# Two heads' maxima subtracted side by side, the last two elements routed one by one, and the loads and fillers around them reordered

### What is the reference?

```python
x = x + attention0(layernorm(x), ctx, ctx)          # one head, padded pairs masked, scale 1/16
x = x + experts0(layernorm(x))                      # 8 experts, 1024 wide, the best one per token, gelu
q, k, v = layernorm(x) @ Wq.T + bq, ctx @ Wk.T + bk, ctx @ Wv.T + bv   # 16 heads of 16
x = x + softmax(q @ k.T / 4) @ v @ Wo.T + bo
x = x + experts1(layernorm(x))                      # 8 experts, two per token, 140 slots each, relu
```

### What does the change do?

The first attention's contexts are loaded ahead of the first two experts' weights. The last two elements are routed one by one (two routes of one element each, with a rank bank of their own), and ranks and places of earlier pairs are computed earlier in their turn. The fillers between the stages change places: values of elements 3, 4 and 7 go elsewhere, and the multiplications without a reader ahead of the first experts go. The second attention begins after the keys of element 6 have been read out, runs ten heads ahead for the first element in place of twelve, and takes the first eight maxima before other work of VectorE. The split maxima are written twice, into rows 0 to 23 and 32 to 55, and a subtraction reads 32 rows in place of 128; from the fourth element on, the subtractions of two heads are issued together, one from each group of rows, into four banks used in turn. Scores use two banks throughout (three before, from the fourth element on), and bank 7 takes what bank 3 held (the second half's maxima, gate logits and ranks), with waits to match.

```diff
-    JOB_BANKS = {("v", 0): (6, 7), ("v", 1): (6, 7), ("k", 0): (0, 1), ("k", 1): (2, 3), ("v", 2): (0, 1), ("v", 3): (2, 3),
-                 ("v", 4): (0, 1), ("v", 5): (0, 1), ("v", 6): (2, 3), ("v", 7): (0, 1), ("k", 6): (2, 3), ("k", 7): (2, 3)}
+    JOB_BANKS = {("v", 0): (6, 7), ("v", 1): (6, 7), ("k", 0): (0, 1), ("k", 1): (2, 3), ("v", 2): (4, 5), ("v", 3): (4, 5),
+                 ("v", 4): (2, 3), ("v", 5): (0, 1), ("v", 6): (2, 3), ("k", 6): (0, 1), ("k", 7): (2, 3), ("v", 7): (4, 4)}
+    ROUTES = [(0, 2), (2, 4), (4, 6), (6, 7), (7, 8)]
...
@@ -244,8 +245,19 @@
             return bank[6 + o if b in SLOT_KEYS else JOB_BANKS["k", b][o]]
+        def route(r):
+            a, b = ROUTES[r]
+            return a // 2, a % 2, b - a
+        RANK_BANK = (7, 7, 7, 7, 6)
+        def step_at(r, n):
+            return 7 * r + n if r < 3 else 21 + (4 * (r - 3) + n if n < 5 else 4 + 3 * (r - 3) + n)
...
-        TWO_BANKS = 3 * NH
+        PAIRED = 3
         def score_bank(n):
-            return n % 2 if n < TWO_BANKS else (n - TWO_BANKS + 2) % 3
...
+            return n % 2
+        def exp_bank(b, h):
+            return (4, 5, 2, 3)[h % 4] if b >= PAIRED else 4 + h % 2
+        AHEAD, FIRST_AHEAD = 12, 10
...
-        MAXB = (7, 3)
+        MAXB = (7, 7)
...
-            empty_slots(0)
-            for u in range(2):
-                load_expert(0, u, u)
-            for b in range(B):
-                if b + 4 < B:
-                    sp.wait_ge(S["o_ps"], b + 1)
-                    load_ctx(b + 4)
-                if b == 5:
-                    empty_slots(1)
+            for b in range(4):
+                sp.wait_ge(S["o_ps"], b + 1)
+                load_ctx(b + 4)
+                if b == 0:
+                    empty_slots(0)
+                elif b > 1:
+                    load_expert(0, b - 2, b - 2)
+            empty_slots(1)
...
-                store_keys(b)
+            store_keys(4)
             for u in range(2):
                 sp.wait_ge(F[0][f"added{u}"], 32 * (NE // 2))
             for n, (a, b) in enumerate(((0, 2), (2, B))):
                 sp.dma_start(gone[:, a:b], acc[0][a * T:b * T, :].rearrange("(b t) d -> t b d", t=T)).then_inc(S[f"x2_in{n}"], 16)
+            store_keys(5)
             store_queries(0)
...
             step(pool.memset(pick_f[:], 0.0))
-            for part in range(3):
+            for row in (0, HPC, 2 * HPC, HW, HW + HPC, HW + 2 * HPC):
                 last = pool.affine_select(out=pick_f[:], in_=pick_f[:], compare_op=ALU.not_equal, fill=-1.0,
-                                        base=-HPC * part, pattern=[[-1, HPC]], channel_multiplier=1)
-                if part < 2:
+                                        base=-row, pattern=[[-1, HPC]], channel_multiplier=1)
...
-                part = [mparts[g][:, r * HPC:(r + 1) * HPC] for r in range(3)]
+                def twice(ap):
+                    return ap.unsqueeze(1).to_broadcast([T, 2, HPC])
+                rows = mparts[g][:, 0:2 * HW].rearrange("p (k c) -> p k c", k=2)
+                part = [rows[:, :, r * HPC:(r + 1) * HPC] for r in range(3)]
                 pool.wait_ge(S["h_max"], b * NH + (g + 1) * HPC)
-                hop(pool.tensor_copy(part[0], hmax[g][:]), 1)
-                pool.tensor_tensor(part[1], hmax[g][:], part[0], ALU.subtract)
-                hop(pool.tensor_tensor(hrest[:], hmax[g][:], part[0], ALU.subtract), 2)
-                pool.tensor_tensor(part[2], hrest[:], part[1], ALU.subtract).then_inc(S["m_parts"], 1)
+                hop(pool.tensor_copy(part[0], twice(hmax[g][:])), 1)
+                pool.tensor_tensor(part[1], twice(hmax[g][:]), part[0], ALU.subtract)
+                hop(pool.tensor_tensor(hrest[:], hmax[g][:], mparts[g][:, 0:HPC], ALU.subtract), 2)
+                pool.tensor_tensor(part[2], twice(hrest[:]), part[1], ALU.subtract).then_inc(S["m_parts"], 1)
             for b in range(B - 2):
...
-            def gate_ranks(p):
-                pe.wait_ge(R[0]["hot"], p + 1)
-                if p:
-                    pe.wait_ge(R[0]["step"], HOPS * (p - 1) + 6)
-                dst = bank[7][0:T, 0:2 * NE].rearrange("p (u e) -> p u e", u=2)
-                mm(dst, tri[:], hots[:, p, 1:3], start=True, stop=False)
+            def gate_ranks(r):
+                p, first, n = route(r)
+                pe.wait_ge(R[0]["hot"], r + 1)
+                if 0 < r < 4:
+                    pe.wait_ge(R[0]["step"], step_at(r - 1, 6))
+                dst = bank[RANK_BANK[r]][0:T, first * NE:(first + n) * NE].rearrange("p (u e) -> p u e", u=n)
+                mm(dst, tri[:], hots[:, p, first + 1:first + 1 + n], start=True, stop=False)
                 for q in range(p):
-                    mm(dst, ones[:], hsum[:, q].unsqueeze(1).to_broadcast([T, 2, NE]), start=False, stop=False)
-                mm(dst, ones[:], hots[:, p, 0:2], start=False, stop=True).then_inc(R[0]["rank"], 1)
+                    mm(dst, ones[:], hsum[:, q].unsqueeze(1).to_broadcast([T, n, NE]), start=False, stop=False)
+                mm(dst, ones[:], hots[:, p, first:first + n], start=False, stop=True).then_inc(R[0]["rank"], 1)
...
+                if b > 3 and b % 2 == 0:
+                    gate_ranks(b // 2 - 2)
                 mix(b)
                 if b + 2 < B:
                     tokens_turn(b + 2)
                 if b:
                     gate_turn(b - 1)
-                if b > 3 and b % 2 == 0:
-                    gate_ranks(b // 2 - 2)
                 project(b)
+                if b == B - 1:
+                    gate_ranks(2)
                 if b:
                     gate_logits(b - 1)
-            gate_ranks(PAIRS - 2)
             pe.wait_ge(S["wk_in"], 16)
             pe.wait_ge(S["s_exp"], B)
             keys(0, 0)
-            keys(0, 1)
             gate_turn(B - 1)
+            keys_step(0, 1, 0)
+            gate_logits(B - 1)
+            gate_ranks(3)
+            keys_step(0, 1, 1).then_inc(S["k_ps"], 1)
+            gate_ranks(4)
             pe.wait_ge(S["x1"], B)
-            job_banks("k", 1)
-            keys_step(1, 0, 0)
-            gate_logits(B - 1)
-            keys_step(1, 0, 1).then_inc(S["k_ps"], 1)
+            keys(1, 0)
             keys(1, 1)
-            gate_ranks(PAIRS - 1)
+            values(2)
             pe.wait_ge(R[0]["seen"], PAIRS)
-            pe.wait_ge(R[0]["step"], HOPS * (PAIRS - 1) + 6)
+            pe.wait_ge(R[0]["step"], step_at(4, 6))
             for q in range(PAIRS):
                 last = mm(bank[7][0:T, 0:NE], ones[:], hsum[:, q], start=(q == 0), stop=(q == PAIRS - 1))
             last.then_inc(R[0]["rank"], 1)
-            for b in (2, 3, 4):
-                values(b)
-            keep_clock(16, 5)
-            pe.wait_ge(S["v_sb"], 2 * 5)
-            pe.wait_ge(S["part_r"], 2)
+            values_pair(3)
+            pe.wait_ge(S["part_r"], 1)
...
+                    values_last(3)
+                    pe.wait_ge(S["part_r"], 2)
+                    pe.wait_ge(S["v_sb"], 2 * 4 - 1)
...
+            values(4)
+            for c in range(DC):
+                last = mm(bank[5][0:T, 0:D], bvT[:, c, :], wT[:, WO, c, :], start=(c == 0), stop=(c == 1))
+            last.then_inc(S["bo_ps"], 1)
...
-                if n == TWO_BANKS:
-                    pe.wait_ge(S["part_r"], PARTS)
...
+                if g == 0 and b > 1:
+                    pe.wait_ge(R[1]["step"], (b - 2) * HOPS2 + 6)
+                elif g == 1 and b:
+                    pe.wait_ge(S["x3"], b)
                 mm(bank[MAXB[g]][:, 0:T], mparts[g][:], ident16[:], start=True, stop=True).then_inc(S["m_ps"], 1)
...
             def head_scoresT(b, u, h):
                 g, j = h // HPC, h % HPC
                 if j == 0:
                     pe.wait_ge(S["m_sb"], DC * b + g + 1)
-                if not (isinstance(b, int) and b == 0 and h < 2):
+                if b == 0 and h == 0:
+                    pe.wait_ge(S["v_sb"], 2 * B)
+                elif b == 0 and h == 1:
+                    pe.wait_ge(S["part_r"], nth_split("q", 1))
+                else:
                     pe.wait_ge(S["h_exp"], b * NH + h - 1)
-                dst = bank[4 + h % 2][0:KP, 0:KT * T]
-                mm(dst.rearrange("p (k t) -> p k t", t=T), pick[:, j, :], mT[g][:].unsqueeze(1).to_broadcast([P, KT, T]),
-                   start=True, stop=False)
+                pick_max(b, h, slice(0, HW))
+                keys_product(b, u, h)
+            def pick_max(b, h, rows):
+                g, j = h // HPC, h % HPC
+                mm(bank[exp_bank(b, h)][0:KP, 0:KT * T].rearrange("p (k t) -> p k t", t=T), pick[rows, j, :],
+                   mT[g][rows].unsqueeze(1).to_broadcast([rows.stop - rows.start, KT, T]), start=True, stop=False)
+            def keys_product(b, u, h):
+                g, j = h // HPC, h % HPC
                 for k in range(KT):
```

(184 more changed lines are left out.)

85 lines of the change are left out of this document (27 added, 58 removed).

### What did one profiled run look like?

The page is one execution under the profiler, slowest core; times in us unless marked ns, Lnnn a source line. Parts: engine busy times, 40 slices in busy tenths (PEclk is TensorE's granted clock), DMA queues, the critical chain, the costliest instruction groups (busy, mean ns, idle before and its releaser), DMA issues.

```text
span 423.6 us, 8841 instructions
## 1 busy us (share of the span) xinstructions
PE 387.4 (91%) x3324; PEld 328.7 (78%) x3324; DVE 183.5 (43%) x585; ACT 178.0 (42%) x487; POOL 133.9 (32%) x310
## 2 busy tenths in 40 slices
PE   7998889999999999688998999999998979999990
PEld 4766667799999999464687888787876669999990
DVE  5356555331222221177886787677662201112100
ACT  1433335434333333145365666565664013344330
POOL 3643433001111111122441533543354301323432
PEclk9999999999999999899999999999999989999996
DMA  7999301555596999324987858696400016888811
GB/s 255 370 408 378 100 22 49 155 185 210 186 269 223 269 249 215 105 71 139 342 193 158 193 131 183 154 258 153 120 9 9 12 43 220 294 273 294 256 22 14
DMA packets 34315, 76.12 MB, mean 180 GB/s; under 512 B 10899, under 2 KB 22429, under 8 KB 30046
## 3 DMA queue, kind: packets, MB, share of 16 engines
q1 hardware_dynamic: 30398, 70.42, 55.2%
q0 software_dynamic: 3712, 4.73, 4.8%
q10 hardware_dynamic: 160, 0.37, 0.3%
HBM read 61.81 MB, written 14.93 MB: 181 GB/s over the span
## 4 chain that ended last, share of the span: by engine, by line
PE 70%; DMA 8%; DVE 6%; SPq 5%; ACT 3%; issue 3%; POOL 3%; POOLq 0%; ACTq 0%; DVEq 0%
PE bank L901 16%; PE bank L911 16%; PE bank L1063 5%; PE bank L1034 5%; PE bank L1048 4%; PE bank L779 4%; DMA ctx<-in_ctx_rows 4%; PE bank L1051 4%; DVE head_max L1793 2%; PE bank L706 2%; PE bank L1081 2%; PE bank L762 2%; PE bank L929 2%; SPq L289 2%; DMA slot_tokens<-xpair,pos 2%
## 5 line engine op out<-in xcount | busy, mean ns | idle before, releaser
L901 PE MATMUL bank<-queries_rest,w 128*128 128x168 f32 (+1 forms) x512 | 73.8, 300 | 1.4 <-DVE queries_rest L1614 1.4
L901 PEld LDWEIGHTS bank<-queries_rest,w 128*128 128x128 f32 x512 | 70.1, 195 | 1.6 <-issue 1.6
L1383 ACT ACTIVATE probsT<-bank 125x336 f32<-125x336 f32 x128 | 56.4, 449 | 33.7 <-PE bank L1051 31.8
L911 PE MATMUL bank<-query_split,w 128*128 128x168 f32 (+1 forms) x512 | 69.9, 295 | 0.0
L1793 DVE TENSOR_REDUCE head_max<-bank 112x1 f32<-112x375 f32 x128 | 65.9, 540 | 9.2 <-PE bank L1034 8.8
L911 PEld LDWEIGHTS bank<-query_split,w 128*128 128x128 f32 x512 | 68.2, 190 | 2.0
L1300 ACT ACTIVATE query_split<-bank,small 128x168 f32<-128x168 f32 (+1 forms) x128 | 42.8, 385 | 43.8 <-PE bank L901 43.5
L1626 DVE TENSOR_SCALAR xpair<-bank,slot_meta 84x256 f32<-84x256 f32 (+1 forms) x32 | 13.9, 475 | 91.2 <-PE bank L929 91.2
L1034 PE MATMUL bank<-key_stack,query_stack 128*112 128x375 bf16 x128 | 42.5, 339 | 2.8 <-DVE head_max L1793 2.5
L1051 PEld LDWEIGHTS bank<-query_stack,key_stack 128*125 128x125 bf16 x384 | 42.2, 137 | 2.5
L519 POOL DMA_INDIRECT expert_rows<-xpair,slot_ids x16 | 15.0, 940 | 87.9 <-DVE xpair L1626 85.5
(11 more groups left out here) (199 smaller groups left out, 549.0 us busy)
## 6 DMA issues: line engine op xcount, KB each, us to landing
w<-in_L_up SPq DMA_DIRECT2D x16, 1024.0 KB, 5.5
w<-in_L_down SPq DMA_DIRECT2D x16, 1024.0 KB, 6.1
key_stack<-key_parts SPq DMA_DIRECT2D x32, 281.2 KB, 4.9
key_parts<-key_split SPq DMA_DIRECT2D x8, 562.5 KB, 6.2
ctx<-in_ctx_rows SPq DMA_DIRECT2D x8, 384.0 KB, 10.4
key_stack<-key_parts SPq DMA_DIRECT2D x16, 187.5 KB, 4.9
query_stack<-query_parts SPq DMA_DIRECT2D x32, 84.0 KB, 3.9
ctxT<-in_ctx_cols SPq DMA_DIRECT2D x1, 1500.0 KB, 16.0
```

Of the source, the lines that this page charges most:

```text
L901: last = mm(bank[1 + q][:, r * CAPS[k]:(r + 1) * CAPS[k]], w1[u][:, c, f * P:(f + 1) * P], xsT[k][u][:, c, :], start=(c == 0), stop=(c == 1))
L911: last = mm(bank[5][:, d * CAPS[k]:(d + 1) * CAPS[k]], w2[u][:, f, d * P:(d + 1) * P], hT[k][:, f, :], start=(f == 0), stop=(f == FC - 1))
L1383: nc.scalar.activation(probsT[i % (2 * QUAD)][:], bank[4 + i % 2][0:KP, 0:KT * T], ACT.Exp, scale=1.0 / HD ** 0.5).then_inc(S["h_exp"], 1)
```

### How long did it take before?

| | before |
|---|---|
| time, median of 3 runs | 429.67 us (426.94 to 430.18) |
| profiled execution | 425.22 us, span 423.6 us |
| TensorE multiplying | 387.4 us, 91% of the span |
| VectorE, ScalarE, GpSimd busy | 183.5, 178.0, 133.9 us |
| chain that ended last | TensorE 70%, DMA 8%, VectorE 6%, ScalarE 3% |
| subtracting the maxima (L1048) | 128 multiplications, 40.6 us |
| maxima (L1793) | 128 reductions of 540 ns, 65.9 us |

### Did it help?

Change in run time: +2.3%.

The change made the kernel slower: 438.42 us (median of 5 runs, 435.43 to 447.09) against 427.73 us of the kernel before (median of 5, 425.18 to 430.18). The ratio is 1.0228, 95% interval 1.0164 to 1.0291.

A forecast was written before the change was run, and what follows sets the result against it. TensorE, carrying the chain of waits for most of the span, was taken to set the end. Gains of 2.5 + 4.0 + 1.0 + 4.5 = 12.0 us took 429.67 to 417.5 us, 412 to 424 in 8 of 10 cases.

The forecast's parts named there:

- Side by side they save 8 x 0.14 = 1.12 us per element: Second attention, fourth element on: paired subtractions in different row groups save 5.6 us in five elements, 4.5 us after give-back.
- I take 2.5 of these 3.7 us: First attention: TensorE's waits of 1.00, 1.48 and 1.23 us shrink by loading contexts first, counting and placing two steps earlier.
- The 4.0 us at the first experts: First experts: dropping 3.19 us of idle multiplications, moving values behind the first turn and routing the last element singly save 4.0 us.
- The 1.0 us at the second attention: Second attention's start: first subtraction after eight maxima instead of twelve saves 1.0 us, though VectorE does the displaced work later.
- Two score banks in place of three give something back: Second attention, fourth element on: two score banks return part of the pairs' 5.6 us, leaving 4.5 us.
- The slow outcome that the prediction named: Seven late elements: pairs run serially, bank 7 and two score banks cost 2 us each: 436 us; slower by over 1%: 0.05.

### Why was the prediction wrong?

The prediction was 417.5 us, a gain of 12.0 us on the 429.67 us then known, in four terms: 2.5 us in the first attention, 4.0 at the first experts, 1.0 at the start of the second attention and 4.5 from subtracting two heads side by side. Measured was a loss of 2.28%, about 9.7 us.

**The main cause is the subtraction on 32 rows.** With all subtractions put back on 128 rows, and otherwise only the split maxima written once in place of twice, the kernel took 427.38 us (ratio to the kernel before 1.0032) in place of 438.42 us (1.0228, and 1.0248 when measured again): 1.96% of the time before, about 8.4 us. With 32 rows for the pairs alone the ratio was 1.0103, so about 3.0 us of it are the pairs and about 5.3 us the single subtractions of the first three elements. At one mean clock, 0.972 to 0.973, the spans are about 426.5 us with 128 rows everywhere, 429 us with the pairs alone on 32 rows and 437 us for the change, so a lower clock isn't the reason.

The trace shows how. Between products of 128 rows, a 32-row product ends about 0.14 us later than one of 128 rows would (0.28 us of the chain in place of 0.14), and the 128-row products behind it are late by another 0.14 us (0.31 in place of 0.17 us). Before the change, the weights of such a product were loaded ahead of it (from 287.86 us for a product that starts at 287.91 us, while another still ran). On 32 rows the load starts only together with its product (both at 296.95 us), and so does the load of the 128-row product behind it (both at 297.24 us); a load takes 0.13 us. The Trainium skill has a rule for this in "TensorEngine Tiling (Array Packing)", Key Properties: "Changing tiling mode (not just tile) drains the TensorE". The trace agrees, with 0.14 us each way.

**The step that failed: "Side by side they save 8 x 0.14 = 1.12 us per element".** The step took it that of two subtractions in different row groups one costs nothing, and put the change from 128 rows to 32 and back at nothing. They do run side by side: a pair takes 0.35 us in the records, two of 128 rows 0.45 us. But the 0.14 us a pair saves is spent on entering 32 rows, and leaving costs another 0.14 us, so a pair is 0.14 us dearer than two plain subtractions: 8 x 0.14 = 1.12 us per element lost, in place of won. Part of it goes into waits that were there: an element with pairs takes 15.6 us on 32 rows and 15.0 us on 128, and about 3.0 us of 5 x 1.12 = 5.6 us reach the end. The prediction also counted five elements only; the change makes the single subtractions of the first three read 32 rows too, where nothing runs beside them. By the chain that is up to 48 x 0.28 = 13.4 us, of which 5 to 8 us reached the end. Why not more isn't shown; with 128 rows TensorE was busy only 2.66 of 4 us in the first element (208 to 212 us), so there were waits to hide in.

The trace of before held a sign of it. Behind the value products, which write 17 columns each, four side by side in strips of 32, the next score product took 0.30 us of the chain in place of 0.16 us:

```profile
293.32 0.70 PE bank L1063 x24
294.02 0.30 PE bank L1034
```

**"I take 2.5 of these 3.7 us" in the first attention: a loss as the change stands.** The prediction counted three waits of TensorE there, 3.7 us together, and expected most of them back from loading the contexts first and counting and placing earlier. It saw that contexts would no longer queue behind 4 MB of weights, but not that the second expert's weights, now issued at 36.2 us behind the contexts, would still be moving when the first scatter is issued: from 46 to 51 us the DMA engines were 0.50 busy, against 0.09 before. The scatter's landing took 4.79 us in place of 2.58 us, TensorE waited 3.24 us in place of 1.48 us, and the granted clock was 0.50, its lower level of 1.2 GHz, from 51 to 56 us. With the old order of the loads put back, on a kernel without pairs, the ratio went from 0.9953 to 0.9849, about 4.4 us, and the clock stayed whole through that stretch. Loading the contexts first bought nothing: with the old order the products that read the fifth context start at 40.01 us, with the new one at 39.96 us. The rest of the term holds: with the old order the last output product of the first attention comes 1.3 us earlier than before (58.77 against 60.08 us). The Trainium skill, "TensorE: Matmul & The Clock Gate", Part 1, tells of this clock that it falls when TensorE stands still and returns with activity; in this stretch the trace agrees, since the clock fell within the 3.24 us without a matmul (0.66 on average from 49 to 50 us, 0.50 behind that).

**The 4.0 us at the first experts, from fewer fillers and single routes, were right, but hidden.** From the last output product of the first attention to the first expert product it is 15.6 us in the change (63.73 to 79.32 us), as in the kernel with the old load order (58.77 to 74.37 us), against 20.5 us before (60.08 to 80.58 us): 4.9 us won. In the change itself the stretch begins 3.65 us later than before, because of the late scatter and the low clock behind it, and 1.3 us of gain are left.

**The 1.0 us at the second attention did not come the way it was forecast.** The first subtraction was to come after eight maxima in place of twelve, and it does: 6.1 us behind the first maximum in place of 8.3, with the old load order. But the second element's output product comes 44.9 us behind the first maximum, against 44.7 us before, so the head start is used up by then. About 1.0 us is won ahead of the first maximum, which comes 116.8 us behind the first expert product in place of 117.8. No run tried this part alone.

**"Two score banks in place of three give something back"** was right in kind: with single order and three banks the kernel is 0.79% faster, about 3.4 us. The runs don't part the banks from the order.

In sum, in parts of the time before: 1.25% and 0.71% lost to 32 rows, 0.79% to pair order with two score banks, 1.04% to the loads, and 1.51% (0.9849) won by all the rest. 1.25 + 0.71 + 0.79 + 1.04 - 1.51 = 2.28%. These are steps from one kernel to the next, each undone on top of the one before, so another order could share them out otherwise. The slow outcome that the prediction named, 436 us, is near the measured time by luck: its mechanism, pairs one after the other and 2 us of waiting per element, is not what happened. An element with pairs became 1.2 us longer (15.6 us in place of 14.4), half of it by 32 rows and half by pair order and the banks.

### What carries over to other kernels?

A product on fewer rows is worth its place only if products of the same kind follow each other: two beside each other between full-height products lost 0.14 us of the chain per pair here, and a lone one 0.28 us. Count the changes between kinds in the stream, not the rows saved, and read the price from a place where the kernel already makes such a change (here the score product behind the value products, 0.30 in place of 0.16 us). When bulk loads are moved behind something urgent, look what small transfer is then issued while they run: here one scatter landed after 4.8 us in place of 2.6, and the old order was about 4.4 us faster, while the wait of 1.00 us that the move was to remove was gone with the old order too.

### What did the runs show of the hardware that was not expected?

- A change between 32-row and 128-row products cost about 0.14 us of the chain in each direction at the whole clock, 2.4 GHz, though a 32-row product by itself takes as long as a 128-row one (0.35 and 0.36 us in the records). At each change the load of weights (0.13 us) began only with its own product, where between 128-row products it ran ahead.
- In both profiles of the change (mean clock 0.946 and 0.953) the granted clock fell from 1.00 to 0.50, the level of 1.2 GHz, at about 262 us in the third element, although TensorE was listed busy 5.00 of 5.00 us just before and just after. It also fell at about 206 us, in the first element. With single subtractions on 128 rows, with pairs on 32 rows as well as without, the profiles show 1.00 through the whole second attention; they are of executions with a mean clock of 0.972 and more. No run tried this by itself, so its cause stays open. It isn't what makes the change slow: at one mean clock, 0.979, the change's spans were 432.2 and 433.5 us and that with all subtractions on 128 rows 424.2 us.
- The first pair's scatter, two indirect DMAs of 112 rows, landed after 2.6 us where the DMA engines had come to rest (0.08 and 0.09 busy from 46 to 51 us), and after 4.6 to 5.2 us in the five kernels where weights still moved (0.42 to 0.53 busy).
